# Summing the products of two heads in PSUM in an adaptive-norm transformer layer on one core

## The diff under test

The products of the two heads of a pair are now summed in one PSUM bank. When head 0's product is there, ScalarE multiplies it in place by the ratio of the two sums of exponentials (`rescale`), then head 1's three matmuls accumulate on it, and VectorE scales the sum by head 1's inverse sum and adds it to `acc`, once a tile of queries instead of twice. VectorE makes the ratio beside the inverse. The remainder of group 0 moves from GpSimd to VectorE, that of group 4 behind the first clip. On TensorE the last part of the values comes after the second group of scores. The residual of the batch before goes to two places in pair 0 and two in pair 1, and what followed it (statistics, normalisations, stores, scatters) comes one pair later.

```diff
@@ -147,6 +147,7 @@
         mv = sb("mv", [P, NT, 2])
         rstd = sb("rstd", [P, NT])
         rl = sb("rl", [P, 2, 2, NT])
+        ratio = sb("ratio", [P, 2, 2, 2])
         nr = sb("nr", [P, 3, NT])
         st6x = sb("st6x", [P, NT, 6])
         mvx = sb("mvx", [P, NT, 2])
...
@@ -554,7 +555,7 @@
 
             def sum_front(pair):
 
-                need(pool, "e_lo_pool", 3 * pair + 1)
+                done(pool, "e_lo", 3 * pair)
                 done(pool, "e32", NG * pair + 1)
                 pool.tensor_tensor(halves(expo[:, 0, :], 1), halves(expo[:, 0, :], 1), expo[:, 1, 0:HALF].rearrange("p (h n) -> p h n", h=2),
                                    ALU.add).then_inc(s["esum"], 1)
...
@@ -622,27 +623,26 @@
                         sum_last(pair - 1)
                     if p == 0:
                         turn_rope(pair)
-                    low_prob(pair, 0)
                     sum_front(pair)
                     if p < NPAIR - 1:
                         turn_rope(pair + 1)
                     low_prob(pair, 2)
                     low_prob(pair, 3)
                     sum_back(pair)
-                    if p in (0, 1, 6, 7):
-                        n = b * SCAT_B + p % 6 + (p // 6) * 2
-                        if p > 0 or not first:
+                    if p in (1, 2, 3, 7):
+                        n = b * SCAT_B + (p - 1 if p < 4 else 3)
+                        if p > 1 or not first:
                             scattered(n - 1)
                         scatter(n)
-                    if p == 2 and not first:
+                    if p == 3 and not first:
                         newton_x(b - 1)
-                    if p == 3 and not last:
+                    if p == 4 and not last:
                         newton(b + 1)
-                    if p in (4, 5) and not first:
-                        modulate(b - 1, (2 * p - 8, 2 * p - 7))
-                    if p == 5 and not first:
+                    if p in (5, 6) and not first:
+                        modulate(b - 1, (2 * p - 10, 2 * p - 9))
+                    if p == 6 and not first:
                         store_tokens(b - 1, True)
-                    if p == 6 and not first:
+                    if p == 7 and not first:
                         load_residual(b)
 
             newton(0)
...
@@ -746,6 +746,12 @@
                 done(act, "e_hi", NG * pair + g)
                 act.activation(expo[:, g, :], clipped[:, g, :], ACT.Exp, scale=SCALE).then_inc(s["e32"], 1)
 
+            def rescale(pair, u, t):
+
+                done(act, "o_mm", 8 * pair + (0, 1, 4, 5)[t])
+                done(act, "rl", 2 * pair + t // 2)
+                act.activation(OP[t % 2], OP[t % 2], ACT.Copy, scale=ratio[:, u, t // 2, t % 2:t % 2 + 1]).then_inc(s["scaled"], 1)
+
             def high_attn(pair, a):
                 done(act, "v_mm", 4 * pair + 3 * a)
                 done(act, "o_mm", 8 * (pair - 1) + 3 + 4 * a)
...
@@ -766,19 +772,25 @@
                 pair = b * NPAIR
                 need(act, "down_mm", b * 3 + 1)
                 copy(cq[:, 0, :], QP, "cq_hi")
-                high_rope(pair, 0)
+                if not first:
+                    rescale(pair - 1, 1, 0)
+                    rescale(pair - 1, 1, 1)
                 need(act, "down_mm", b * 3 + 2)
                 act.activation(ckT[:, 0, :], SB[0], ACT.Copy)
-                done(act, "esum", 2 * pair - 1)
+                done(act, "esum_step", 2 * pair - 2)
                 copy(ck32, SB[0], "ck32")
                 if not first:
                     high_attn(pair - 1, 1)
+                high_rope(pair, 0)
                 high_query(pair, 0, 0)
                 high_query(pair, 1, 0)
                 need(act, "kr_fold", b + 1)
                 copy(kr[:, 0, :], SB[0], "kr_hi")
                 need(act, "ckt_mm", b + 1)
                 act.activation(ck[:, 0, :, :], SB[1].rearrange("p (t n) -> p t n", t=NT), ACT.Copy).then_inc(s["ckt_hi"], 1)
+                if not first:
+                    rescale(pair - 1, 1, 2)
+                    rescale(pair - 1, 1, 3)
 
             def batch(b, first, last):
 
...
@@ -789,6 +801,8 @@
                     tokens = not follows and not last
                     exps(pair, 0)
                     if p > 0:
+                        rescale(pair - 1, u, 0)
+                        rescale(pair - 1, u, 1)
                         high_attn(pair - 1, 1)
                     if tokens:
                         high_token(b + 1, 0)
...
@@ -801,7 +815,11 @@
                         high_query(pair + 1, 0, u)
                         high_rope(pair + 1, u)
                     exps(pair, 3)
+                    if p > 0:
+                        rescale(pair - 1, u, 2)
                     high_attn(pair, 0)
+                    if p > 0:
+                        rescale(pair - 1, u, 3)
                     if follows:
                         high_query(pair + 1, 1, u)
                     if tokens:
...
@@ -862,11 +884,11 @@
 
         @block.tensor
         def _(pe):
-            def split3(o, wgt, act_, first=True, last=True):
-
-                pe.matmul(o, wgt(0), act_(0), start=first, stop=False)
-                pe.matmul(o, wgt(1), act_(0), start=False, stop=False)
-                return pe.matmul(o, wgt(0), act_(1), start=False, stop=last)
+            def split3(o, wgt, act_, first=True, last=True, held=False):
+
+                pe.matmul(o, wgt(0), act_(0), start=first, stop=False, skip_group_check=held)
+                pe.matmul(o, wgt(1), act_(0), start=False, stop=False, skip_group_check=held)
+                return pe.matmul(o, wgt(0), act_(1), start=False, stop=last, skip_group_check=held)
 
             pe.wait_ge(s["con_in"], 80)
             need(pe, "sm", 2)
...
@@ -953,19 +975,18 @@
 
                 if part == 0:
                     done(pe, "a_lo", 2 * (pair - 1))
-                    done(pe, "e_lo_pool", 3 * pair)
-                    done(pe, "e_lo", 2 * pair)
+                    done(pe, "e_lo", 3 * pair + 1)
                     weigh(0, 0, 0, 0, 0, HALF, True, False)
                     mm = weigh(0, 1, 1, 0, P, P, False, True)
                 if part == 1:
                     done(pe, "a_lo", 2 * (pair - 1) + 1)
-                    done(pe, "e_lo_pool", 3 * pair + 1)
+                    done(pe, "e_lo_pool", 2 * pair)
                     mm = weigh(1, 0, 2, 0, 0, HALF, True, False)
                 if part == 2:
-                    done(pe, "e_lo_pool", 3 * pair + 2)
+                    done(pe, "e_lo_pool", 2 * pair + 1)
                     mm = weigh(1, 1, 3, 0, 0, HALF, False, False)
                 if part == 3:
-                    done(pe, "e_lo", 2 * pair + 1)
+                    done(pe, "e_lo", 3 * pair + 2)
                     weigh(1, 2, 4, 0, 0, HALF, False, False)
                     mm = weigh(1, 3, 1, HALF, P, P, False, True)
                 mm.then_inc(s["v_mm"], 1)
...
@@ -986,8 +1007,11 @@
                     pe.wait_ge(ow_slot[u], 8 * pair + (16 if u == 0 else 8))
                 if n % 4 == 0:
                     done(pe, "a_lo", 2 * pair + n // 4)
-                done(pe, "o_add", 8 * pair + (n - 2))
-                split3(OP[n % 2], lambda k: attn[:, t // 2, k, h, t % 2 * P:(t % 2 + 1) * P], lambda k: ow[:, u, h, k, :]).then_inc(s["o_mm"], 1)
+                if h == 0:
+                    done(pe, "o_add", 4 * pair + (t - 2))
+                else:
+                    done(pe, "scaled", 4 * pair + t)
+                split3(OP[n % 2], lambda k: attn[:, t // 2, k, h, t % 2 * P:(t % 2 + 1) * P], lambda k: ow[:, u, h, k, :], first=(h == 0), held=(h == 1)).then_inc(s["o_mm"], 1)
 
             def transpose_tokens(b, k):
 
...
@@ -1065,13 +1089,13 @@
                         project(back, 1 - u, 0)
                         values(back, 2)
                         project(back, 1 - u, 1)
-                        values(back, 3)
                     elif not first:
                         project(back, 1, 6)
                     if p == 0:
                         need(pe, "ckt_lo", b + 1)
                     scores(pair, u, 1)
                     if p > 0:
+                        values(back, 3)
                         project(back, 1 - u, 2)
                     elif not first:
                         project(back, 1, 7)
...
@@ -1334,21 +1358,25 @@
 
             def inverse_sums(pair, u, a):
                 done(dve, "lcol", 2 * pair + a)
-                V.reciprocal(rl[:, u, a, :], LC[a]).then_inc(s["rl"], 1)
+                V.reciprocal(rl[:, u, a, :], LC[a]).then_inc(s["rl_1"], 1)
+                done(dve, "rl_1", 2 * pair + a)
+                V.tensor_tensor(ratio[:, u, a, :], LC[a][:, 2:4], rl[:, u, a, 0:2], ALU.mult).then_inc(s["rl"], 1)
 
             def add_out(pair, u, n, b):
 
                 h, t = OUTS[n]
+                if h == 0:
+                    return
                 done(dve, "o_mm", 8 * pair + n)
```

(41 more changed lines are left out.)

## What the kernel has to compute

```python
# 8 batches of 512 tokens, width 512; 16 heads of 128, and 64 rotary dimensions
mod = (_silu(c) @ wmod).reshape(8, 6, 1, -1)
sa, ca, ga, sb, cb, gb = (mod[:, i] for i in range(6))     # ga, gb: magnitude at least 0.25
h = _layernorm(x) * (1 + ca) + sa
c_Q, c_KV = h @ W_DQ.T, h @ W_DKV.T                        # latents of 128
q = concat(heads(c_Q @ W_UQ.T), rope(heads(c_Q @ W_QR.T)))
k = concat(heads(c_KV @ W_UK.T), rope(h @ W_KR.T))
v = heads(c_KV @ W_UV.T)
weights = softmax(causal(clip(q @ k.T, -80, 80)) / sqrt(192))
x = x + ga * (merge(weights @ v) @ W_O.T)
h = _layernorm(x) * (1 + cb) + sb
# two of 8 experts for each token, each a dense W plus 4096 scattered entries of its own
x = x + gb * moe(h)
```

## Where the time went without the edit

| | before |
|---|---|
| time, median of 3 | 2251.97 us |
| profiled execution | 2246.67 us, span 2245.0 us |
| TensorE matmul busy | 1867.4 us (83%), 8882 matmuls |
| VectorE busy | 1526.2 us (68%) |
| ScalarE busy | 833.4 us (37%) |
| GpSimd busy | 1038.9 us (46%) |

### Profiler output for the unedited kernel

How to read it: one execution, slowest core, us unless ns; L and a number is a source line. 1 busy time by engine, 2 the same in 40 slices (tenths; PEclk the granted TensorE clock), 3 DMA queues, 4 the chain that set the end, 5 groups by cost and what they waited for, 6 DMA issues and landing times. The chain is left out here.

```text
span 2245.0 us, 31238 instructions
## 1 busy us (share of the span) xinstructions
PE 1867.4 (83%) x8882; PEld 1516.8 (68%) x8882; DVE 1526.2 (68%) x2677; ACT 833.4 (37%) x1387; POOL 1038.9 (46%) x1124
## 2 busy tenths in 40 slices
PE   5646799889889988998998899899899677999860
PEld 5214587678767766876777687677678676887640
DVE  2424588887687778878777877888788767323446
ACT  0013344334434433443453444445345342333220
POOL 0101455457356635745663574467358431224434
PEclk9757899999999999999999999999999655999985
DMA  4476522313321322232232223223123542456877
GB/s 135 153 258 213 146 76 76 104 57 104 110 76 57 128 85 76 88 118 65 75 128 76 85 85 119 66 76 127 66 76 119 186 155 75 155 166 210 281 258 247
DMA packets 135333, 278.17 MB, mean 124 GB/s; under 512 B 20584, under 2 KB 43752, under 8 KB 134888
## 3 DMA queue, kind: packets, MB, share of 16 engines
q1 hardware_dynamic: 112912, 215.51, 28.2%
q0 software_dynamic: 22240, 60.44, 9.1%
HBM read 209.12 MB, written 66.79 MB: 123 GB/s over the span
## 5 line engine op out<-in xcount | busy, mean ns | idle before, releaser
L867 PE MATMUL ps<-arena 128*128 128x512 f32 (+1 forms) x1280 | 509.7, 398 | 116.7 <-DVE work L1352 49.9
L868 PE MATMUL ps<-arena 128*128 128x512 f32 (+1 forms) x1280 | 487.9, 381 | 0.0
L869 PE MATMUL ps<-arena 128*128 128x512 f32 (+1 forms) x1280 | 486.0, 380 | 0.0
L550 POOL TENSOR_TENSOR arena<-small,arena 128x512 fp32r<-128x512 f32 x192 | 282.3, 1471 | 431.6 <-ACT small L747 431.6
L745 ACT ACTIVATE arena<-small 128x512 fp32r<-128x512 f32 x320 | 202.1, 632 | 692.9 <-DVE small L1322 688.5
L867 PEld LDWEIGHTS ps<-arena 128*128 128x128 f32 x1280 | 251.4, 196 | 219.9 <-issue 78.5
L1352 DVE SCALAR_TENSOR_TENSOR work<-ps,rl,work 128x512 f32<-128x512 f32 x480 | 348.8, 742 | 33.0 <-PE ps L869 31.1
L869 PEld LDWEIGHTS ps<-arena 128*128 128x128 f32 x1280 | 249.8, 195 | 45.9
L868 PEld LDWEIGHTS ps<-arena 128*128 128x128 f32 x1280 | 251.6, 197 | 34.9
L1322 DVE SCALAR_TENSOR_TENSOR small<-ps,con 128x512 f32<-128x512 f32 x320 | 217.1, 678 | 79.3 <-PE ps L945 79.1
L710 ACT ACTIVATE arena<-ps 128x512 fp32r<-128x512 f32 (+1 forms) x304 | 168.3, 572 | 164.3 <-PE ps L869 123.8
(11 more groups left out here) (233 smaller groups left out, 3325.9 us busy)
## 6 DMA issues: line engine op xcount, KB each, us to landing
arena<-head_o SPq DMA_DIRECT2D x64, 1024.0 KB, 4.8
hw<-head_w SPq DMA_DIRECT2D x64, 512.0 KB, 3.6
pair_d<-small SPq DMA_DIRECT2D x78, 256.0 KB, 2.1
work<-in_x SPq DMA_DIRECT2D x8, 1024.0 KB, 7.1
head_o<-arena SPq DMA_DIRECT2D x16, 512.0 KB, 3.0
work<-in_x POOLq DMA_DIRECT2D x8, 1024.0 KB, 6.2
table_d<-zeros SPq DMA_DIRECT2D x4, 2048.0 KB, 16.2
x_d<-work SPq DMA_DIRECT2D x8, 1024.0 KB, 4.3
```

The costliest lines, as they stand in the source:

```text
L550: pool.tensor_tensor(prob[:, g, 1, :], expo[:, g, :], prob[:, g, 0, :].bitcast(F32), ALU.subtract).then_inc(s["e_lo_pool"], 1)
L867: pe.matmul(o, wgt(0), act_(0), start=first, stop=False)
L868: pe.matmul(o, wgt(1), act_(0), start=False, stop=False)
L869: return pe.matmul(o, wgt(0), act_(1), start=False, stop=last)
```

## Forecast, written ahead of the run

It took TensorE, nearly full and emptied mostly by VectorE, as the bound: 49.9, 33.4 and 21 us of waits and slow matmuls, about 104, less 22 for new waits, leaves about 82; 2252 - 82 = 2170 us, 8 in 10 between 2105 and 2235.

## Measured

Run time went up by 1.4%.

The changed kernel takes 2289.52 us, median of 4 runs (2279.95 to 2292.11), against 2251.73 us for the kernel before in the same runs: ratio 1.0143, 95% interval 1.0119 to 1.0168. It is slower by 1.4%, and the prediction of 2170 us was wrong in its direction. The profiled execution took 2289.91 us, its span is 2288.0 us.

The account below looks back on a forecast made before the run.

Parts of the forecast that it names:

- 49.9 us of waits for VectorE's additions: Attention pairs, 250 to 1800 us: TensorE waiting for scaled additions that clear the output banks; 49.9 us counted towards the gain.
- 33.4 us of waits for the low half of a query: Once a batch, four residual tiles crowd pair 0: TensorE's 7 waits of up to 5.5 us, 33.4 us counted towards the gain.
- 21 us of slow matmuls: After such a query wait, 512-column matmuls ran at 0.63 us instead of 0.39 for 7.8 us; 7 x 3 = 21 us.
- 22 us for all new waits: TensorE waiting for ScalarE's rescaling and VectorE's new remainder: estimated 0.35 us a pair, 64 pairs, 22 us given back.
- the rescalings late behind the exponentials: Strongest opposing case: TensorE stopped some 1.3 us in each half-pair, 166 us, about 2315 us; slower by over 0.5% given 0.10.
- Spreading the residual over two pairs: Residual tiles spread over two pairs, halving pair 0's crowd; the query waits (33.4 us) and slow matmuls (21 us) counted towards gain.
- 3 us a batch: Price of slow matmuls after the query wait in pair 0: 7.8 x (1 - 0.39/0.63), some 3 us each batch.
- VectorE is what stops TensorE in these pairs: Attention pairs: TensorE is nearly full, in tenths 8 or 9 in almost every slice, and mostly VectorE empties it.
- 146 foreseen: ScalarE, 37% busy, gains 256 rescalings at about 572 ns, 146 us.
- 190 - 64 = 126: VectorE loses 256 output additions at 742 ns, 190 us, and gains 64 remainders at about 1.0 us, some 64 us.

## Afterwards

### Why the prediction was wrong

The prediction booked 104 us of TensorE's time as gain (49.9 us of waits for VectorE's additions, 33.4 us of waits for the low half of a query, 21 us of slow matmuls), gave back 22 us for all new waits, and came to 2170 us. The kernel took 2289.52 us, against 2251.73 us before.

- **The main cause.** TensorE's wait for an addition became a longer wait for a rescaling. The rescaling of head 0's third tile stands on ScalarE behind the two exponentials of score group 3, and those stand behind a clip that VectorE reaches late. All 49 of TensorE's waits for rescalings, 82.4 us, end with that one instruction. With it moved ahead of the two exponentials and nothing else touched, the kernel took 2253.96 us instead of 2289.52 us, 0.9984 of the time before. About half of that gain is shorter waiting (21.9 us of idle time in the profiles), the other half faster matmuls (19.5 us, at a granted clock of 0.903 instead of 0.89).

- **The step that failed: 0.35 us a pair for all new waits, 22 us.** The waits for rescalings alone were 82.4 us, 1.7 us each; a rescaling took 651 ns where 572 were assumed. The prediction had named this, the rescalings late behind the exponentials, as the way to a slower kernel, but gave it 1.3 us in both halves of every pair and a chance of 0.10. In fact the first half costs nothing (no wait ends with the first two rescalings). The second costs 0.2 us in the two pairs of a batch where VectorE has no side work and up to 3.4 us in the five where it has. So the mechanism was at hand; what was missing was VectorE's side work, which makes the clip late that the exponentials wait for.

- **The other end of the same chain.** The group-0 remainder that moved to VectorE stands ahead of those clips and delays the values too. With it back on GpSimd the kernel took 2260.16 us (1.0015), TensorE's waits for remainders falling from 20.3 to 5.5 us. Moving one piece of VectorE's side work behind the clip of group 3 gave 2258.71 us (1.0002), the waits for rescalings falling to 57.5 us. Three edits at three points of one chain each take back all or nearly all of the loss, and two of them together, the rescaling ahead and the remainder back, bring no more (2252.74 us). My reading is that the change made a chain longer than TensorE's work beside it, and that shortening it anywhere was enough to meet the next limit.

- **The releaser that a wait names was taken for its cause.** The 49.9 us of waits for additions were taken as gain because the additions go. Counting the additions of each pair in order of time, of the 58.0 us of waits for all output additions (49.9 and 8.1 us for their two forms) 43.4 us ended with the sixth and 13.4 us with the fifth; both stand behind the clip of group 3 on VectorE, and were late with it. With the additions left out of the kernel before, and nothing put in their place, it took 2224.02 us, ratio 0.984: 36 us of 2252, a part of the wait and not all of it, for 178.4 us less work of VectorE. Of that work 156.6 us turned into waiting at two places, for TensorE's scores and for ScalarE's queries: those additions had filled time in which VectorE would have stood still.

- **Spreading the residual over two pairs was priced as a gain, up to 33.4 us of waits and 21 us of slow matmuls.** The waits for the low half of a query fell to 21.5 us, but 10.6 us of waits for the low half of the attention output came beside them, 32.1 in all. The other two residual tiles now stand in pair 1 ahead of the clips, and there TensorE's waits for the rescaling are longest, 3.3 us and 23.3 us in all. With the side work one pair later, five pairs of a batch have it ahead of a third rescaling and not four. The mean granted clock is 0.895 before and 0.89 after, and matmul busy time rose by 15.8 us, so the slow matmuls did not go. (Their 3 us a batch had been worked out from durations that overlap; from start to start those matmuls took 0.43 us against 0.23, which makes it some 3.6.)

- **What was right.** VectorE is what stops TensorE in these pairs, the additions did leave that list (58.0 to 5.3 us), and the moved work has about the predicted size (ScalarE 144 us more, for 146 foreseen; VectorE 100 us less, for 190 - 64 = 126). The sum in PSUM alone, with the group-0 remainder, residual, side work and values as before, took 2253.12 us, 0.9972 (0.9959 to 0.9985). That is a gain of only 0.3%: in that kernel the waits for rescalings are 52.7 us, in place of 49.9 us for additions. What made the changed kernel slower than before, and not merely no faster, is the rescaling together with the work moved beside it: without the moved work it took 0.9972 of the time before, and with the moved work but without the rescaling 0.9991 (2254.78 us).

The Trainium skill, Perfetto Trace Analysis, Optimization Strategy, says to look for the gaps of the engine to be kept busy, find the instruction that ends each, and make that dependency start sooner or complete faster. The runs agree as far as an earlier start goes: starting the third rescaling earlier was worth 1.6%. Deleting the additions that the trace named, 58.0 us of waits, gave only 36 us, and the gap moved to other instructions of the same late engine.

The price of the moved work shows in steps, each a kernel with one thing more than the last. With head 0's additions left out of the kernel before: 2224.02 us, ratio 0.984. With the residual, the side work and the scatters moved, the remainder of group 4 behind the first clip and the small operations for the ratio: 2297.14 us, 1.0175. With the last part of the values later: 2245.91 us, 0.995. With the remainder of group 0 on VectorE: 2254.78 us, 0.9991. With the rescaling, which is the changed kernel: 2289.52 us, 1.0143. So the moved work costs 3.4% where the values stand as before, and the later values take 2.2% of it back. In the second of these kernels 40.9 us of TensorE's waits end with one remainder of VectorE that takes 3.4 to 4.2 us beside GpSimd's instructions, instead of 0.68 us. Open is which of the moved pieces does this, since none was tried by itself, and the steps do not simply add: the remainder of group 0 is worth 0.4% without the rescaling and 1.3% with it.

### What to carry to other kernels

A wait's releaser can be only the last instruction of a late queue, as it was here. Before its time is booked as gain, count which instance releases, walk back on its engine, and ask what TensorE meets next if that instance is gone. When work moves to another engine, price the place in that engine's order, with all that stands ahead of it and what those wait for, not the engine's mean load: ScalarE was 37% busy before the change, and its third rescaling was late by the two exponentials in front of it and by the clip that they waited for.

### What the runs showed that I had not expected

- Removing 178.4 us of VectorE's work from the kernel brought 36 us; 156.6 us of it became waiting at other points.
- One ScalarE instruction moved up by two places in the list was worth 1.6%, as much as leaving out all 256 rescalings (2253.96 against 2254.78 us). Half of it was a higher granted clock of TensorE, 0.903 instead of 0.89.
- One subtraction of VectorE, 128x512, took 0.67 to 0.69 us where no two-operand instruction of GpSimd ran beside it and up to 4.2 us beside one, ending some 0.55 us after GpSimd's.
- A rescaling in place, PSUM to PSUM with a scale for each partition, took 651 ns, longer than ScalarE's 128x512 copies from PSUM to SBUF in the same kernel (593 ns, L710) and its exponentials from SBUF to SBUF (630 ns). The Trainium skill, ScalarE: Activation LUTs, Step-by-step: what each stage is for, says that PSUM is the lower-latency destination for ScalarE; these rows do not show it, but they cannot settle it either, since the rescaling alone reads a scale for each partition.
